# Loads in the order of need, and each split of a weight matrix in its own place in the engines' lists

### Which function is being tuned?

```python
x = x + tanh(g_xattn) * xattn(layernorm(x), ctx, ctx, mask, Wq, bq, Wk, bk, Wv, bv, Wo, bo)
x = x + tanh(g_ffn)   * ffn(layernorm(x), ...)

def xattn(query, key, value, mask, ...):        # 16 heads of 16 columns
    q, k, v = query @ Wq.T + bq, key @ Wk.T + bk, value @ Wv.T + bv
    scores = where(mask, -1e9, q k^T / sqrt(16))
    return (softmax(scores) @ v) @ Wo.T + bo

def ffn(x, ...):
    q = rope(x) @ Wq.T + bq;  k = rope(x) @ Wk.T + bk;  v = x @ Wv.T + bv
    attn_out = causal_attention(q, k, v) @ out_proj_w.T + out_proj_b
    x1 = layer_norm(x + attn_out, ln1_w, ln1_b)
    gates = softmax(x1 @ gate_w.T + gate_b);  top 2 of 8 experts are kept
    moe_out = sum over the two of gate * (x1 @ expert_w[e].T + expert_b[e])
    return layer_norm(x1 + moe_out, ln2_w, ln2_b)
```

### What was edited?

The opening list of loads has a new order, with tiles 0 and 1 ahead of the weights; the first two matrices change places; there are six stage buffers for matrices where there were five (one buffer less for `u`, one less for `x1`). Each split stands at a place of its own in the lists of rounds 1 to 3, instead of in three blocks. The tanh of the gains, the key biases, the selection matrices and the small splits of the gate move to later places too.

```diff
-W_STAGES = 5
+W_STAGES = 6
-U_SLOTS = 3
-X1_SLOTS = 8
+U_SLOTS = 2
+X1_SLOTS = 7
+WEIGHTS_FIRST = 8
-SPLITS = ("Av", "Ak", "Aq", "Ao", "Bk", "Bq", "Bv", "Bo",
+SPLITS = ("Ak", "Av", "Aq", "Ao", "Bk", "Bq", "Bv", "Bo",
           "E0", "E1", "E2", "E3", "E4", "E5", "E6", "E7")
-LATER = (("Av", "Ak", "Aq", "Ao", "Bk", "Bq"), ("Bv", "Bo", "E0", "E1", "E2"), ("E3", "E4", "E5", "E6", "E7"))
...
 sync_program, the opening list:
+            load_tile(0)
+            load_tile(1)
+            load_weight(SPLITS[0])
+            load_weight(SPLITS[1])
+            load_x(2)
+            load_weight(SPLITS[2])
+            sp.dma_start(head_rows[:], dram["head_rows"]).then_inc(sem["ld_cols"], 16)
+            sp.dma_start(bias_cols[:], dram["bias_cols"]).then_inc(sem["ld_cols"], 16)
             for n, g in enumerate(("g_xattn", "g_ffn")):
                 load_row(gains[:, n:n + 1], dram[g], "ld_gains")
-            load_x(0)
-            for m in SPLITS[:3]:
-                load_weight(m)
-            sp.dma_start(bias_cols[:], dram["bias_cols"]).then_inc(sem["ld_cols"], 16)
             load_row(rows["bv_A"][:], row_src["bv_A"], "ld_rows_A")
-            load_mask(0)
-            sp.dma_start(head_rows[:], dram["head_rows"]).then_inc(sem["ld_head"], 16)
-            load_tile(1)
+            load_mask(2)
+            load_tile(3)
+            load_weight(SPLITS[3])
             load_row(rows["bo_A"][:], row_src["bo_A"], "ld_bo_A")
-            for m in SPLITS[3:W_STAGES]:
+            for m in SPLITS[4:W_STAGES]:
                 load_weight(m)
...
+            for m in SPLITS[W_STAGES:WEIGHTS_FIRST]:
+                load_weight(m)
...
             for r in rounds:
-                for t in range(PAIR * r + 2, PAIR * (r + 1) + 2):
-                    load_tile(t)
-                if r < len(LATER):
-
-                    for m in SPLITS[W_STAGES + splits_before(r):W_STAGES + splits_before(r + 1)]:
+                if r >= 1:
+                    for t in range(PAIR * (r + 1), PAIR * (r + 2)):
+                        load_tile(t)
+                if r == 1:
+                    for m in SPLITS[WEIGHTS_FIRST:]:
                         load_weight(m)
...
 scalar_program:
-            act.wait_ge(sem["ld_gains"], 32)
-            act.activation(tanh_gains[:], gains[:], ACT.Tanh)
...
             for r in rounds:
                 raw_values("B", 2 * r - 9)
+                if r == 3:
+                    split_high("Ao")
+                    split_high("Bk")
+                if r == 4:
+                    small_parts()
                 max_transposed("A", 2 * r - 6)
...
+                if r == 3:
+                    split_high("Bq")
+                    split_high("Bv")
                 raw_values("A", 2 * r - 6)
...
+                if r == 3:
+                    split_high("Bo")
                 high_part("A_o_t", o_t["A"], "A_ot", ("A_o_mm", 1), 2 * r - 6)
...
-                later(r)
+                if r == 2:
+                    split_high("Ak")
+                    split_high("Av")
                 high_part_of_pair("x_t", xn_t, "xn", ("A_q_mm",), 2 * r - 4)
...
+                if r == 3:
+                    split_high("E0")
+                    split_high("E1")
                 seed_scores_t(2 * r - 5)
+                if r == 3:
+                    split_high("E2")
                 max_transposed("A", 2 * r - 5)
...
+                if r == 3:
+                    split_high("E3")
+                    split_high("E4")
                 raw_values("A", 2 * r - 5)
+                if r == 2:
+                    split_high("Aq")
+                    tanh_of_gains()
                 keep_keys("A", r - 2)
...
+                if r == 3:
+                    split_high("E5")
...
+                if r == 3:
+                    split_high("E6")
+                    split_high("E7")
                 seed_scores_t(2 * r - 4)
...
 vector_program: split_low of E6, E7 in round 3 ahead of maxima("A", 2 * r - 4); of Ao, Bk, Bq, Bv, Bo, E0 to E5
 at six places of round 2; and
-                later(r)
+                if r == 1:
+                    split_low("Ak")
+                    split_low("Av")
                 low_part_of_pair("x_t", xn_t, "xn", 2 * r - 2)
...
                 normalise("A", 2 * r - 3)
+                if r == 1:
+                    split_low("Aq")
                 add_values("A", 2 * r - 2)
...
 gpsimd_program:
-                if r == 2:
-                    fold_gains()
...
+                if r == 4:
+                    fold_gains()
...
-                if r == 0:
+                if r == 1:
                     key_bias("A")
                     key_bias("B")
                     make_picks()
```

More of the change, by code:

```diff
@@ L110 @@
     "ld_x0", "ld_x1", "ld_x2", "ld_x3", "ld_x4", "ld_x5", "ld_c0", "ld_c1", "ld_c2", "ld_c3", "ld_c4",
-    "ld_c5", "ld_w0", "ld_w1", "ld_w2", "ld_w3", "ld_w4", "ld_rows_A", "ld_cols", "ld_head",
+    "ld_c5", "ld_w0", "ld_w1", "ld_w2", "ld_w3", "ld_w4", "ld_w5", "ld_rows_A", "ld_cols",
     "ld_bo_A", "ld_rows_B", "ld_rows", "ld_gains", "store",
     "c_zero", "c_zero_bias", "c_ident", "c_dve", "c_ident_bf", "c_pick_zero", "c_pick",
-    "c_fold_A", "w_a", "w_b", "w_gate_a", "w_gate_b", "w_bias_a", "w_bias_b",
+    "c_fold_A", "w_a", "w_b", "w_gate_b", "w_bias_b",
     "st_A", "st_B", "st_1", "st_2", "mv_A", "mv_B", "mv_1", "mv_2", "ve_A", "ve_B", "ve_1", "ve_2", "rstd_A", "rstd_B",
@@ L121 @@
     "B_ot_a", "xn_b", "rope_t_b", "y_t_b", "u_t_b", "A_ot_b", "B_ot_b", "ctx_a", "ctx_b",
-    "A_k_mm", "A_v_mm", "A_q_mm", "B_q_mm", "B_k_mm", "B_v_mm", "A_o_mm", "B_o_mm",
+    "A_k_mm", "A_v_mm", "A_q_mm", "B_q_mm", "B_k_mm", "B_v_mm", "A_o_mm", "B_o_mm", "c_cols",
     "A_qh", "B_qh", "A_kh", "B_kh",
@@ L300, in slot_loads @@
             return 16 * (t // slots + 1)
-        def splits_before(r):
-            return sum(len(ms) for ms in LATER[:r])
         last_lag = 5
@@ L361, in sync_program @@
             load_row(rows["bv_B"][:], row_src["bv_B"], "ld_rows_B")
-            for t in range(2, 2):
-                load_tile(t)
+            for m in SPLITS[W_STAGES:WEIGHTS_FIRST]:
+                load_weight(m)
             for n in ("bo_B", "ln1_w", "ln1_b", "ln2_w", "ln2_b"):
@@ L536, in transpose_max @@
                 pe.wait_ge(sem[tag + "_nm"], t + 1)
+                if tag == "A" and t == 0:
+                    pe.wait_ge(sem["c_pick"], 2)
                 bank = work_bank(tag + "_max_t", t)
@@ L741, in keep_keys @@
                 act.wait_ge(sem[tag + "_k_mm"], pair + 1)
+                if pair == 0:
+                    if tag == "A":
+                        act.wait_ge(sem["c_cols"], 1 if tag == "A" else 2)
                 bank = work_bank(tag + "_k", pair)
@@ L783, in gate_exponentials, with tanh_of_gains, small_parts @@
                     sem["gate_exp"], 1)
[L785 to L792, removed]
-            act.wait_ge(sem["ld_gains"], 32)
-            act.activation(tanh_gains[:], gains[:], ACT.Tanh)
+            def tanh_of_gains():
+                act.wait_ge(sem["ld_gains"], 32)
+                act.activation(tanh_gains[:], gains[:], ACT.Tanh)
+            def small_parts():
+                act.wait_ge(sem["ld_rows"], 16 * 10)
+                act.activation(gate_w[:, :, 0, :], gate_f[:], ACT.Copy)
+                act.activation(expert_bias[:], bias_f[:], ACT.Copy)
             for r in rounds:
                 raw_values("B", 2 * r - 9)
+                if r == 3:
[3 more added lines that the diff above has]
+                    small_parts()
                 max_transposed("A", 2 * r - 6)
@@ L844, in split_low @@
                 dve.tensor_tensor(dst[1], w_stage[n % W_STAGES][:], dst[0].bitcast(F32), ALU.subtract).then_inc(sem["w_b"], 1)
[L846 to L849, removed]
             norm_of = {"A": (lambda t: x_in[t % X_SLOTS], "xn"), "B": (lambda t: x1[t % X1_SLOTS], "yn"),
@@ L1063, in vector_program @@
                 statistics("1", 2 * r - 8)
+                if r == 3:
+                    split_low("E6")
+                    split_low("E7")
                 maxima("A", 2 * r - 4)
@@ L1087, in vector_program @@
                 low_part("B_o_t", o_t["B"], "B_ot", 2 * r - 7)
+                if r == 2:
+                    split_low("Ao")
+                    split_low("Bk")
+                    split_low("Bq")
+                    split_low("Bv")
                 inverse_sums("A", 2 * r - 4)
@@ L1092, in vector_program @@
                 add_values("A", 2 * r - 3)
+                if r == 2:
+                    split_low("Bo")
                 low_part("A_o_t", o_t["A"], "A_ot", 2 * r - 4)
@@ L1115, in vector_program @@
                 expert_sum(3, 2 * r - 8)
+                if r == 2:
+                    split_low("E0")
+                    split_low("E1")
+                    split_low("E2")
                 low_part_of_pair("rope_t", rope_t, "rope_t", 2 * r - 4)
@@ L1130, in vector_program @@
                 maxima("B", 2 * r - 5)
```

(15 more changed lines are left out.)

### Where does the old version spend its time?

How to read it: one execution, slowest core, us unless ns; L and a number is a source line. 1 busy time by engine, 2 the same in 40 slices (tenths; PEclk the granted TensorE clock), 3 DMA queues, 4 the chain that set the end, 5 groups by cost and what they waited for, 6 DMA issues and landing times.

```text
span 879.7 us, 23929 instructions
## 1 busy us (share of the span) xinstructions
PE 769.9 (88%) x9348; PEld 618.6 (70%) x9348; DVE 667.9 (76%) x1908; ACT 563.0 (64%) x1268; POOL 474.7 (54%) x854
## 2 busy tenths in 40 slices
PE   0456777999999999999999999999999999998894
PEld 0335656777877778777777787777877877766673
DVE  3344364978888887979797888888797978788665
ACT  2535676776767677777677686767777767764310
POOL 4423234476656566565657665656656565555344
PEclk9999889999999999999999999999999999999877
DMA  7300000000010100000000001010000000000000
GB/s 210 123 15 15 15 15 15 16 15 28 2 35 8 33 10 15 27 16 28 16 27 15 28 1 35 8 34 8 16 27 8 8 8 8 8 8 7 7 7 18
DMA packets 33568, 20.71 MB, mean 24 GB/s; under 512 B 11672, under 2 KB 33456, under 8 KB 33456
## 3 DMA queue, kind: packets, MB, share of 16 engines
q1 hardware_dynamic: 33456, 19.19, 7.5%
HBM read 14.99 MB, written 4.19 MB: 22 GB/s over the span
## 4 chain that ended last, share of the span: by engine, by line
PE 52%; ACT 28%; DVE 13%; issue 3%; SPq 2%; POOL 1%; DMA 1%; POOLq 0%; DVEq 0%
PE bank L394 25%; PE bank L510 8%; ACT bank L715 7%; PE bank L529 7%; DVE neg_max_A L938 5%; ACT bank L724 5%; ACT probs_A L762 4%; ACT probs_B L762 4%; ACT k_heads_B L745 4%; PE bank L548 3%; PE bank L566 3%; DVE moe L1047 2%; PE bank L578 2%; PE bank L538 1%; ACT q_heads_B L734 1%
## 5 line engine op out<-in xcount | busy, mean ns | idle before, releaser
L1235 POOL TENSOR_SCALAR_AFFINE_SELECT probs_B<-probs_B 128x512 f32<-128x512 f32 x128 | 77.3, 640 | 198.5 <-ACT probs_B L762 198.5
L1047 DVE SCALAR_TENSOR_TENSOR moe<-bank,gates,moe 128x256 f32<-128x256 f32 x256 | 123.1, 481 | 23.6 <-PE bank L394 11.5
L724 ACT ACTIVATE bank<-mask_add 128x512 f32<-128x512 bf16 x128 | 76.6, 602 | 58.2 <-DVE neg_max_A L938 58.2
L394 PE MATMUL bank<-w_expertsa,u_t_a 128*128 128x512 f32 x256 | 108.6, 424 | 0.3 <-ACT o_raw L770 0.3
L394 PE MATMUL bank<-w_expertsb,u_t_a 128*128 128x512 f32 x256 | 102.3, 400 | 0.0
L394 PE MATMUL bank<-w_expertsa,u_t_b 128*128 128x512 f32 x256 | 102.1, 399 | 0.0
L938 DVE TENSOR_REDUCE neg_max_B<-bank 128x4 f32<-128x512 f32 x128 | 79.3, 682 | 12.1 <-PE bank L510 12.0
L938 DVE TENSOR_REDUCE neg_max_A<-bank 128x4 f32<-128x512 f32 x128 | 79.5, 683 | 8.7 <-PE bank L510 7.9
L715 ACT ACTIVATE bank<-mask_add 128x512 f32<-128x512 bf16 x128 | 69.9, 629 | 0.0
L715 ACT ACTIVATE bank<-causal_add 128x512 f32<-128x512 bf16 x128 | 69.7, 623 | 0.0
L762 ACT ACTIVATE probs_A<-bank 128x512 f32<-128x512 f32 x128 | 66.2, 603 | 4.4 <-PE bank L548 2.6
(11 more groups left out here) (222 smaller groups left out, 2423.7 us busy)
## 6 DMA issues: line engine op xcount, KB each, us to landing
x_in<-in_x SPq DMA_DIRECT2D x32, 128.0 KB, 2.1
ctx_t<-in_ctxT SPq DMA_DIRECT2D x32, 128.0 KB, 2.2
out<-y_out SPq DMA_DIRECT2D x32, 128.0 KB, 1.7
w_stage<-in_expertsT SPq DMA_DIRECT2D x8, 256.0 KB, 4.3
mask_u<-in_masks SPq DMA_DIRECT2D x32, 32.0 KB, 2.1
w_stage<-in_in_projT SPq DMA_DIRECT2D x3, 256.0 KB, 4.0
w_stage<-in_WvT SPq DMA_DIRECT2D x1, 256.0 KB, 3.6
w_stage<-in_WkT SPq DMA_DIRECT2D x1, 256.0 KB, 4.1
```

Source lines behind the costliest of these rows:

```text
L394: done = pe.matmul(out_ap, l, r, start=n == 0, stop=n == len(terms) - 1)
L724: act.activation(score_banks[g][:].rearrange("p (h k) -> p h k", k=P), mask_add[t % MASK_SLOTS][:, 1:2, :].to_broadcast([P, GROUP, P]), AC ...
L1047: dve.scalar_tensor_tensor(out=moe[(e + 1) % 2][:], in0=bank[:, (e % 2) * EMBED:(e % 2 + 1) * EMBED], scalar=gates[:, e:e + 1], in1=moe[e ...
L1235: pool.affine_select(out=part, in_=part, compare_op=ALU.is_ge, fill=0.0, base=0, pattern=[[0, GROUP], [1, P]], channel_multiplier=-1).then ...
```

### How long did it take before?

| | |
|---|---|
| time, median of 3 runs | 881.77 us (881.32 to 884.08) |
| the profiled execution | 881.49 us, span 879.7 us |
| PE busy | 769.9 us, 88% of the span |
| DVE busy | 667.9 us, 76% |
| ACT busy | 563.0 us, 64% |
| POOL busy | 474.7 us, 54% |
| HBM read, written | 14.99 MB, 4.19 MB |

### What did the forecast say?

The prediction took the order of the lists, not an engine, to hold the start, and TensorE's work to bound the kernel later. It summed 881.8 - 21 - 3 + 3 = 861 us, 8 times in 10 between 855 and 867.

### Did it help?

Faster: a run takes 2.9% less time than it did.

| | before | changed |
|---|---|---|
| time, median | 881.99 us (881.32 to 884.08, 4 runs) | 856.28 us (853.67 to 859.03, 4 runs) |
| ratio | | 0.9705, 95% interval 0.9669 to 0.9741 |
| the profiled execution | 881.49 us, span 879.7 us | 855.28 us, span 853.6 us |

The changed kernel is 25.7 us faster. In a later set of runs it took 857.82 us and the kernel before 880.64 us (ratio 0.9738, 0.972 to 0.9756).

The account below looks back on a forecast made before the run.

Parts of the forecast that it names:

- blocks of splits: Start of the kernel: DVE and ACT wait there for matrices not yet needed, 3.72 us and 4.43 us on two loads.
- What the prediction put on the loads: Opening loads: tiles 0 and 1 first, then three matrices, the third at about 10 us; key product near 9 us.
- First scores 20 to 22 us earlier: Tile 0, filling stage: first scores at 19 to 22 us instead of 41.66, counted as 21 us gained.
- The five low parts of experts, 3 us: Chain of waits before the change: five low parts of experts, 2.98 us, leave their place, counted as 3 us gained.
- 0 to 4 us given back, taken as 3: Filling stage: thirteen splits move in, about 0.63 us each on ACT and DVE, mostly in waiting time; 3 us lost.
- Later, TensorE's work bounds the kernel and is unchanged, so the shift reaches the end.: After the filling stage: TensorE's unchanged work sets the pace, so the early gain stays whole to the end.
- the two smaller buffer rings: Buffers for `u` and `x1`, one fewer each: claimed to bring no wait.
- The way to the other side: Filling stage: thirteen splits, 16 us, and two expert loads at 4.43 us join the chain, giving 885 us; slower 0.02.

Follow-up runs that it names:

- E6, E7: Not a run but an expert's matrix; the changed kernel with its low part and another expert's moved behind the maxima of tile 2 took 855.92 us.

### Why was the prediction right, and which of its terms were off?

**The main cause is the place of the splits.** The changed kernel took 856.28 us where the kernel before took 881.99. The prediction said that ScalarE and VectorE stood in blocks of splits waiting for matrices nobody needed yet, while tile 0 was loaded. That is shown: with all 16 splits put back into their three blocks, and everything else of the change kept, the kernel took 881.88 us, against 882.67 us for the kernel before (ratio 0.9993, 0.9981 to 1.0005), and the first maxima, VectorE's of the scores of tile 0 in A, came at 44.7 us instead of 21.0. The gain was gone whole. With the places of the splits alone it took 864.98 us, 17.7 us less than before. The other part of the gain is the new order of loads together with the late key biases and selection matrices.

**What the prediction put on the loads was only half the story.** It told the gain as "tiles 0 and 1 are loaded first, then three matrices", and mentioned the late key biases and selection matrices only as something that follows and slows VectorE a little. It slowed VectorE's subtraction beside the selection matrices not at all (0.44 us at 15.35 us in the changed kernel, as in the kernel before). The runs showed that moving these 6 to 7 us of GpSimd's work is a part of the gain of its own: put back ahead of the reciprocal root of tile 0, it made the kernel 865.31 us, with the first maxima at 29.2 us. The new loads and the sixth stage buffer without that move are worth nothing in the time (864.98 us without them, 865.31 us with them; 2.0 us at tile 6 in the traces). And the move without the new loads is worth nothing either, 868.95 us: the key biases now stand behind the context of tile 2, and with the old loads tile 2's mask lands near 21.4 us. After the splits there were two holds one behind the other, GpSimd's list and tile 2's load, and only lifting both brought the last part, some 9 us by the medians (865.3 to 856.3; by the changed kernel's second set of runs, 857.8 us, it is 7.5). The sixth stage buffer was not taken back by itself.

**First scores 20 to 22 us earlier.** The prediction forecast them at 19 to 22 us; they came at 18.86 us, 22.8 us earlier than 41.66. The estimates of its steps nearly held: the third matrix at about 10 us (its split began at 9.38), the key product near 9 us (8.21). For the third matrix it counted seven issues ahead in the kernel before; its trace has six. This term, taken as 21 us, was 1.8 us too small.

**The five low parts of experts, 3 us.** In the chain of the kernel before they took 2.98 us ahead of tile 1's maxima. The step from the start of the first maxima of A of tile 0 to that of tile 1 went from 20.96 us to 18.69 and 17.83 us in the two traces of the changed kernel, 2.3 and 3.1 us shorter. So the size agrees, though no run moved these five alone. A difference of this size can hold some of TensorE's clock: with the blocks put back the step was 20.00 us at the same order of this work as before, and six matmuls in its chain took 0.98 us instead of 1.66.

**0 to 4 us given back, taken as 3.** This was the term most out of size. Thirteen splits now lie in the filling stage, and only the few that stand right ahead of a step of the chain cost time. From tile 1's maxima to tile 2's the step grew from 19.79 us to 21.40 and 21.17, by 1.4 to 1.6 us. Moving only the low parts of E6 and E7 behind those maxima brought it down to 20.00 us. That was most of what was given back in this step. In the chain of waits of the changed kernel up to there stand, besides these two low parts, two single high parts and one single low part of experts, 0.5 to 0.6 us each; all other splits ran beside it. (The prediction's 0.63 us for a split is ScalarE's; VectorE's low part takes 0.69 us where nothing holds it.)

**No term for the rest of the filling stage.** The three steps between these maxima from tile 2 to tile 5 sum to 74.98 us before, and to 72.33 and 74.16 us in the two traces of the changed kernel, 2.7 and 0.8 us less. 1.4 us of the first figure (the step from tile 2 to tile 3, 24.44 us against 25.81) go with TensorE's granted clock: the first scores of B took 1.15 us at clock 1.00, and 2.09 us in the kernel before at 0.51. The second trace, of the same kernel, has a clock of 0.59 there and 25.77 us for the step. The remainder was not taken apart.

The sums: predicted -21 - 3 + 3 = -21 us. Measured at tile 6 in the first trace, -22.8 - 2.3 + 1.6 - 2.6 = -26.1 us; in the second -23.0 - 3.1 + 1.4 - 0.8 = -25.5 us. The forecast of 861 us lay 4.7 us above the measured 856.28: the first term was too small, the one given back too large, and the rest of the filling stage had none.

**"Later, TensorE's work bounds the kernel and is unchanged, so the shift reaches the end."** This held: the two kernels are 26.1 us apart at the maxima of tile 6, of tile 10 and at the end, and 25.5, 25.6 and 23.6 us in the second trace of the changed kernel, which lost 2 us after the last tile's maxima. That the two smaller buffer rings bring no wait held too: the kernel with the blocks put back has them, and took no longer than the kernel before. **The way to the other side**, all thirteen splits and two expert loads in the chain (given as 885 us; 881.8 - 21 + 16.4 + 8.9 is 886), did not happen. In the changed kernel the loads of experts began at 24.2 us and their first high part ran only at 37.9 us, and no split of an expert waited for its transfer. VectorE did wait for ScalarE's high parts, 3.9 us for one of B and 2.7 us for those of experts.

### What carries over to other kernels?

Where engines work through their lists in order, one piece of set-up that waits for its data holds everything behind it, however early that data was loaded; ask for each item of set-up who needs it first, and put it into idle time just ahead of that. Lifting one hold shows the next, often on an engine that looks idle over the span (GpSimd here, at 54%), so single parts of a change can be worth nothing and the same parts together 9 us. Gain made in the filling stage reaches the end, here 23.6 to 26.1 us of it, where one engine is bound afterwards; the start of the same step for each tile shows where it is made.

### What did the runs show of the hardware?

**The granted clock reads 1.00 where TensorE ran at the lower level.** In the stretch from 25 to 29 us of the kernel before, the clock column shows 1.00, and its matmuls of 256 columns start 0.21 us apart:

```profile
25.00:29.00 4.00, 3.59 (x14) 2.92 (x14) 3.92 (x6) 1.12 (x4) 3.69 (x6) 1.00 0.80 233
```

```profile
26.08 0.41 PE L394 MATMUL bank<-ctx_ab_b,w_Aka 128*128 128x256 f32 x1
...
26.29 0.41 PE L394 MATMUL bank<-ctx_ab_a,w_Akb 128*128 128x256 f32 x1
```

The twelve such matmuls from 25.70 to 28.21 us start 0.21 us apart, but for the first gap. 256 columns in 0.213 us are 1.2 GHz. In the changed kernel both levels stand within one product:

```profile
16.29 0.27 PE L395 MATMUL bank<-xn_t_a,w_Aqa 128*128 128x256 f32 x1
16.40 0.28 PE L395 MATMUL bank<-xn_t_b,w_Aqa 128*128 128x256 f32 x1
...
17.09 0.42 PE L395 MATMUL bank<-xn_t_a,w_Aqa 128*128 128x256 f32 x1
17.30 0.41 PE L395 MATMUL bank<-xn_t_b,w_Aqa 128*128 128x256 f32 x1
```

They start 0.11 us apart up to 16.76 us and 0.21 us apart from 16.88 on, where the granted clock is 0.50 (from 17 to 18 us); TensorE had been idle for 3.01 us up to 15.83 us and busy since. So the changed kernel's lower mean clock (0.952 against 0.975) is no sign of a loss. The difference lies in the first 77 us, where the mean is 0.71 against 1.00, and there the column differs and the matmuls hardly do: the 16 first scores of tile 0 took 2.13 us in both kernels. The Trainium skill's page "TensorE: Matmul & The Clock Gate", in the section "Wait — 56ns, not 53.3ns?", puts the distance of back to back matmuls at the number of columns over 1.2 GHz, or over 2.4 GHz and 2.5 ns more. By that, 256 columns make 213 and 109 ns, and both traces agree.

**GpSimd's selections hold VectorE's subtractions of two tensors.** In the kernel before, the low part of Bk took 2.49 us beside a selection matrix, and 0.69 us is what the same operation takes elsewhere:

```profile
14.92 2.27 POOL L1265 TENSOR_SCALAR_AFFINE_SELECT pick<-pick 128x2048 bf16<-128x2048 bf16 x1
15.25 2.49 DVE L844 TENSOR_TENSOR w_Bkb<-w_stage,w_Bka 128x512 fp32r<-128x512 f32 x1
...
22.30 0.69 DVE L844 TENSOR_TENSOR w_Bqb<-w_stage,w_Bqa 128x512 fp32r<-128x512 f32 x1 [4.57 <-ACT w_Bqa L691]
```

VectorE's instruction ends at 17.74 us, 0.55 us after GpSimd's. The Trainium skill's page "SBUF — State Buffer", in the section "SBUF: two separate sides", says that the two engines share one pair of ports, and that a VectorE operation with two inputs in SBUF and a GpSimd operation that reads SBUF lock each other out of it: the one that starts second waits until the first ends. Both operations are of these kinds, and the trace agrees: VectorE's started second, 0.33 us after GpSimd's.
